# Attention scores of a two-layer AdaLN block: three fp32r products per score tile replaced by one fp32 product, with the two heads of a pair interleaved on the row halves of TensorE

### What does this kernel compute?

```python
q = apply_rotary_emb(q, cos, sin)
k = apply_rotary_emb(k, cos, sin)
scores = jnp.einsum('bhid,bhjd->bhij', q, k, preferred_element_type=jnp.float32) * scale
causal = jnp.tril(jnp.ones((seq_len, seq_len), dtype=bool))
scores = jnp.where(causal, scores, -jnp.inf)
probs = jax.nn.softmax(scores, axis=-1).astype(x.dtype)
out = jnp.einsum('bhij,bhjd->bhid', probs, v, preferred_element_type=jnp.float32).astype(x.dtype)
```

### Which lines change?

The rotated queries and keys stay as plain fp32 in `qk`, now four units deep, and the rounding on ScalarE and the subtraction on GpSimd (and the rounding of the last unit on VectorE) are gone. `scores` takes a unit instead of a head: four fp32 matmuls, the two heads in turn on row halves 0 to 63 and 64 to 127, with one semaphore increment by 2 at the end of the pair. In the loop the pair's scores stand behind both transposes of the unit before. The adds now wait for the scores that last used their buffer.

```diff
-        qk = sb("qk", [P, 2, 2 * T])
-        qk_hi = sb("qk_hi", [P, QK_DEPTH, 2 * T], F32R)
-        qk_lo = sb("qk_lo", [P, QK_DEPTH, 2 * T], F32R)
+        qk = sb("qk", [P, QK_DEPTH, 2 * T])
...
             def add_turned(u):
                 dve.wait_ge(turned_sin, u + 1)
                 dve.wait_ge(turned_cos, u + 1)
-                dve.tensor_tensor(qk[:, u % 2, :], rope_a[:, u % 2, :], rope_b[:, u % 2, :], ALU.add)\
+                if u >= QK_DEPTH:
+                    dve.wait_ge(s_ps, 2 * (u - QK_DEPTH) + 2)
+                dve.tensor_tensor(qk[:, u % QK_DEPTH, :], rope_a[:, u % 2, :], rope_b[:, u % 2, :], ALU.add)\
                    .then_inc(added_by_dve, 1)
...
-            dve.tensor_copy(qk_hi[:, (UNITS - 1) % QK_DEPTH, :], qk[:, (UNITS - 1) % 2, :]).then_inc(last_rounded, 1)
...
-            def split_qk(u):
-
-                pool.wait_ge(*(last_rounded, 1) if u == UNITS - 1 else (qk_rounded, u + 1))
-                pool.tensor_tensor(qk_lo[:, u % QK_DEPTH, :], qk[:, u % 2, :], qk_hi[:, u % QK_DEPTH, :].bitcast(F32),
-                                   ALU.subtract).then_inc(qk_split, 1)
...
-            def round_qk(u):
-                act.wait_ge(*added(u))
-                if u >= QK_DEPTH:
-                    act.wait_ge(s_ps, 2 * (u - QK_DEPTH) + 2)
-                act.activation(qk_hi[:, u % QK_DEPTH, :], qk[:, u % 2, :], ACT.Copy).then_inc(qk_rounded, 1)
...
-            def scores(h):
-                u, side = h // 2, slice((h % 2) * DH, (h % 2 + 1) * DH)
-                pe.wait_ge(qk_split, u + 1)
+            def scores(u):
+
+                pe.wait_ge(*added(u))
                 if u == UNITS - 2:
                     pe.wait_ge(swapped, UNITS)
                     pe.wait_ge(turned_cos, UNITS)
                 elif u == UNITS - 1:
-                    pe.wait_ge(exp_done, h - 3)
+                    pe.wait_ge(exp_done, 2 * u - 2)
                 elif u >= 1:
-                    pe.wait_ge(exp_done, h - 1)
-                s = score_bank(h)
-                hi, lo = qk_hi[side, u % QK_DEPTH, :], qk_lo[side, u % QK_DEPTH, :]
-                k = slice(T, T + P), slice(T, 2 * T)
-                three_products(s[:, 0:P], hi[:, 0:P], lo[:, 0:P], hi[:, k[0]], lo[:, k[0]])
-                three_products(s[:, P:3 * P], hi[:, P:T], lo[:, P:T], hi[:, k[1]], lo[:, k[1]]).then_inc(s_ps, 1)
+                    pe.wait_ge(exp_done, 2 * u)
+                for queries, keys in ((slice(0, P), slice(T, T + P)), (slice(P, T), slice(T, 2 * T))):
+                    for h in (2 * u, 2 * u + 1):
+                        side = slice((h % 2) * DH, (h % 2 + 1) * DH)
+                        pair = qk[side, u % QK_DEPTH, :]
+                        at = slice(0, P) if queries.start == 0 else slice(P, 3 * P)
+                        last = pe.matmul(score_bank(h)[:, at], pair[:, queries], pair[:, keys], start=True, stop=True)
+                last.then_inc(s_ps, 2)
...
             pe.wait_ge(uv1_split, 1)
+            pe.wait_ge(each["gated"][1], nth("gated", CHOOSE))
             scores(0)
-            pe.wait_ge(each["gated"][1], nth("gated", CHOOSE))
-            scores(1)
...
             to_d_major(ATTEND, 1, halves(bank[7]))
+            scores(1)
             for side in range(2):
-                scores(2 + side)
                 transpose_probs(side)
...
             for u in range(1, TAIL):
                 for side in range(2):
-                    scores(2 * u + 2 + side)
                     transpose_probs(2 * u + side)
+                scores(u + 1)
                 if u + AHEAD < UNITS:
                     project(u + AHEAD)
...
+            scores(TAIL + 1)
             for side in range(2):
-                scores(2 * TAIL + 2 + side)
                 transpose_probs(2 * TAIL + side)
-            for side in range(2):
-                scores(2 * TAIL + 4 + side)
+            scores(TAIL + 2)
...
-            scores(2 * TAIL + 6)
-            scores(2 * TAIL + 7)
+            scores(TAIL + 3)
```

More of the change, by code:

```diff
@@ L221, in program @@
         }
[L223 to L226, removed]
+        qk_ps, swapped, turned_cos, turned_sin, added_by_dve, added_by_pool = (
+            sem(f"attend_{n}") for n in ("qk_ps", "swapped", "turned_cos", "turned_sin", "added_by_dve", "added_by_pool"))
         oT_ps, oT_out, y_add = (sem(f"attend_{n}") for n in ("oT_ps", "oT", "y_add"))
@@ L561, in _ @@
             find_moments(GELU, 0)
-            dve.wait_ge(*added(UNITS - 1))
-            dve.wait_ge(s_ps, 2 * (UNITS - 1 - QK_DEPTH) + 2)
-            dve.tensor_copy(qk_hi[:, (UNITS - 1) % QK_DEPTH, :], qk[:, (UNITS - 1) % 2, :]).then_inc(last_rounded, 1)
             row_max(2 * TAIL + 4)
@@ L665, in add_turned @@
                 pool.wait_ge(turned_cos, u + 1)
-                pool.tensor_tensor(qk[:, u % 2, :], rope_a[:, u % 2, :], rope_b[:, u % 2, :], ALU.add)\
+                if u >= QK_DEPTH:
+                    pool.wait_ge(s_ps, 2 * (u - QK_DEPTH) + 2)
+                pool.tensor_tensor(qk[:, u % QK_DEPTH, :], rope_a[:, u % 2, :], rope_b[:, u % 2, :], ALU.add)\
                     .then_inc(added_by_pool, 1)
-            def split_qk(u):
-                pool.wait_ge(*(last_rounded, 1) if u == UNITS - 1 else (qk_rounded, u + 1))
-                pool.tensor_tensor(qk_lo[:, u % QK_DEPTH, :], qk[:, u % 2, :], qk_hi[:, u % QK_DEPTH, :].bitcast(F32),
-                                   ALU.subtract).then_inc(qk_split, 1)
             pool.wait_ge(s_attn_c, 32)
             for u in range(UNITS):
-                if u == 1:
-                    split_qk(0)
                 if u == 2:
                     find_rstd(ATTEND, 1)
-                    split_qk(1)
                 times_sine(u)
-                if u > 3:
-                    split_qk(u - 1)
                 if u in ADDED_BY_POOL:
@@ L688, in _ @@
                     find_low(pool, ATTEND, 1)
-                    split_qk(2)
                 if u in (AHEAD - 1, AHEAD + 1):
@@ L699, in _ @@
                     add_step(pool, ATTEND, 0)
-            split_qk(UNITS - 1)
             find_rstd(GELU, 0)
@@ L811, in heads_out @@
                 act.activation(oT[:, u % 2, :], weigh_bank(u)[:, 0:T], ACT.Copy).then_inc(oT_out, 1)
-            def round_qk(u):
-                act.wait_ge(*added(u))
-                if u >= QK_DEPTH:
-                    act.wait_ge(s_ps, 2 * (u - QK_DEPTH) + 2)
-                act.activation(qk_hi[:, u % QK_DEPTH, :], qk[:, u % 2, :], ACT.Copy).then_inc(qk_rounded, 1)
-            round_qk(0)
             for q in range(4):
                 v_out(0, q, bank[V_BANKS[q]][:, :], 512)
-            round_qk(1)
             for h in range(2):
@@ L832, in _ @@
             probs_out(0)
-            round_qk(2)
             probs_out(1)
@@ L840, in _ @@
                     probs_out(2 * u + side)
-                    if u == 1 and side == 0:
-                        round_qk(3)
                     exps(2 * u + 2 + side)
-                if u + AHEAD - 2 < UNITS - 1:
-                    round_qk(u + AHEAD - 2)
             heads_out(TAIL - 1)
```

### Where does the old version spend its time?

One profiled execution on the slowest core, in us unless ns is written; L12 is line 12 of the kernel. 1 busy time (PEld: TensorE's weight loads), 2 busy tenths in 40 slices (PEclk: granted clock), 3 DMA queues, 4 the chain that ended last, 5 costly groups with the idle time before them and its releaser, 6 DMA issues.

```text
span 163.2 us, 2813 instructions; the slowest of 8 cores (155.5 to 163.2 us)
## 1 busy us (share of the span) xinstructions
PE 145.5 (89%) x862; PEld 111.4 (68%) x864; DVE 124.8 (76%) x396; ACT 83.0 (51%) x247; POOL 90.2 (55%) x88
## 2 busy tenths in 40 slices
PE   6799999499699968999999699789999989979993
PEld 2464787277498745787878478578788866767783
DVE  4458269785959997949969955997688997988751
ACT  4050260271364464544568345567678846887620
POOL 4354256843604994919675451638767967505600
PEclk9999999758969995555899758999999987999999
DMA  4730599300000000000000000000000000000000
GB/s 121 183 108 0 160 262 264 100 0 0 0 0 0 0 4 2 0 0 4 0 4 0 0 0 4 0 0 2 6 0 0 0 0 4 0 2 2 4 32 32
DMA packets 3387, 5.31 MB, mean 33 GB/s; under 512 B 789, under 2 KB 2332, under 8 KB 3372
## 3 DMA queue, kind: packets, MB, share of 16 engines
q1 hardware_dynamic: 3132, 5.06, 11.2%
q0 software_dynamic: 96, 0.07, 0.2%
q10 hardware_dynamic: 144, 0.00, 0.0%
HBM read 4.86 MB, written 0.26 MB: 31 GB/s over the span
## 4 chain that ended last, share of the span: by engine, by line
PE 63%; DVE 27%; issue 3%; DMA 3%; ACT 1%; SPq 0%; POOL 0%; DVEq 0%; ACTq 0%
PE bank L879 8%; PE bank L1123 7%; PE bank L1138 6%; DVE xn L328 6%; PE bank L881 5%; PE bank L880 5%; DVE probs L506 4%; DVE probs L505 4%; PE bank L1014 3%; PE bank L1163 3%; DMA x<-in_x_dram 3%; PE bank L1076 2%; PE bank L900 2%; DVE bank L497 2%; PE bank L1083 2%
## 5 line engine op out<-in xcount | busy, mean ns | idle before, releaser
L659 POOL TENSOR_TENSOR rope_b<-rope_s,rope_tab 128x512 f32<-128x512 f32 x16 | 20.7, 1297 | 18.5 <-DVE rope_s L476 18.4
L672 POOL TENSOR_TENSOR qk_lo<-qk,qk_hi 128x512 fp32r<-128x512 f32 x16 | 21.3, 1329 | 17.4 <-ACT qk_hi L817 16.0
L792 ACT ACTIVATE probsT<-bank 128x384 f32<-128x384 f32 x32 | 15.5, 491 | 19.2 <-PE bank L1123 18.6
L1123 PE MATMUL bank<-ident,probs 128*128 128x128 f32 x96 | 19.1, 316 | 4.0 <-DVE probs L506 3.9
L879 PE MATMUL bank<-qk_hi 64*128 64x128 f32 (+1 forms) x64 | 21.3, 347 | 0.0
L495 DVE CUSTOM_DVE_ANT_0 bank<-bank,causal 128x128 f32<-128x128 f32 x32 | 9.6, 298 | 12.3 <-PE bank L881 12.2
L1138 PE MATMUL bank<-probsT,val 128*64 128x256 f32 (+1 forms) x128 | 16.4, 388 | 2.2 <-ACT probsT L792 2.2
L881 PE MATMUL bank<-qk_lo,qk_hi 64*128 64x128 f32 (+1 forms) x64 | 18.2, 291 | 0.0
L880 PE MATMUL bank<-qk_hi,qk_lo 64*128 64x128 f32 (+1 forms) x64 | 18.1, 291 | 0.0
L506 DVE TENSOR_SCALAR probs<-probs,inv 128x256 f32<-128x256 f32 x32 | 17.2, 539 | 0.0
L1123 PEld LDWEIGHTS bank<-ident,probs 128*128 128x128 f32 x96 | 10.9, 152 | 8.8 <-DVE probs L506 5.1
(11 more groups left out here) (147 smaller groups left out, 360.9 us busy)
## 6 DMA issues: line engine op xcount, KB each, us to landing
w_attn<-in_w_attn_dram SPq DMA_DIRECT2D x3, 512.0 KB, 6.7
wmod<-in_wmod_dram SPq DMA_DIRECT2D x4, 192.0 KB, 3.9
w<-in_w_dram SPq DMA_DIRECT2D x2, 256.0 KB, 5.5
rope_tab<-in_rope_dram SPq DMA_DIRECT2D x1, 512.0 KB, 8.8
woT<-in_woT_dram SPq DMA_DIRECT2D x1, 512.0 KB, 10.9
x<-in_x_dram SPq DMA_DIRECT2D x2, 128.0 KB, 3.4
out_dram<-x SPq DMA_DIRECT2D x2, 128.0 KB, 1.8
m<-in_m_dram SPq DMA_DIRECT2D x1, 128.0 KB, 3.7
```

Source lines behind the costliest of these rows:

```text
L659: pool.tensor_tensor(rope_b[:, u % 2, :], rope_s[:, u % 2, :], rope_tab[:, 2:4, :].rearrange("p a t -> p (a t)"), ALU.mult)\
L672: pool.tensor_tensor(qk_lo[:, u % QK_DEPTH, :], qk[:, u % 2, :], qk_hi[:, u % QK_DEPTH, :].bitcast(F32), ALU.subtract).then_inc(qk_split, 1)
L792: act.activation(probsT[:, h % 4, :], bank[4 + h % 2][:, 0:3 * P], ACT.Copy).then_inc(pT, 1)
L1123: last = pe.transpose(bank[4 + h % 2][:, cols], probs[:, h % 4, cols], ident[:, :])
```

### What were the times without the change?

| what | value |
|---|---|
| median time, us | 164.33 |
| the profiled execution: span of its slowest core, core 0, us | 163.2 |
| spans of all cores, us | 155.5 to 163.2 |
| mean granted TensorE clock, core 0 | 0.885 |
| TensorE matmul busy, us | 145.5 (89%) |
| VectorE busy, us | 124.8 (76%) |
| ScalarE busy, us | 83.0 (51%) |
| GpSimd busy, us | 90.2 (55%) |
| GpSimd, `qk_lo` subtraction x16, us | 21.3, mean 1.329 |
| ScalarE, `qk_hi` rounding, mean us | 0.632 |
| granted clock, 70 to 80 us | 0.57 |
| granted clock, 90 to 100 us | 0.66 |
| granted clock, 100 to 130 us | 1.00 |

### What happened to the run time?

Change in run time: +4.7%.

The change made the kernel slower: 171.18 us against 165.06 us, medians of six runs each, ratio 1.047 with a 95% interval of 1.034 to 1.061. (The ratio leaves disturbed runs out, so it lies a little above the quotient of the two medians.)

What follows compares the result with a forecast made beforehand. The prediction took a VectorE loop waiting for transposes and scores, no longer TensorE, as the bound: loop +2 us, start and tail -1.5, low clock +2, in sum +2.5 us, 166.8 us, range 157 to 175.

Steps and rivals of the forecast that it cites:

- a ring through VectorE, the transposes and the scores: Attention loop: scores wait for transposes, these for VectorE's last division, row maxima for scores; 5.6 us a unit before contention.
- The forecast of the idle: Attention loop: VectorE idles each unit for transposes 0.48, scores 0.80 and drain about 0.3, 1.6 us together.
- the pair's scores would overlap on the row halves: Scores in the loop: a pair's fp32 matmuls take 0.8 us, if the row halves overlap.
- the contention would stay: Attention loop: GpSimd's add starts behind the sine product and meets VectorE's divisions, about 1.0 us in most units.
- The sum of 6.5 us for each of eleven units: Attention loop: VectorE work 4.0, idle 1.6 and contention about 1.0 us; 11 units 71.5 us against 69.5.
- 2 us for the clock: Attention loop: TensorE idles a third of it, so a few units run at the low clock, about +2 us net.
- The start and the tail, -1.5 us: Before and behind the loop: rounding and subtraction leave the latency, about -1.5 us for both together.
- The forecast of +2.5 us, 166.8 us: Whole kernel: loop +2, start and tail -1.5, low clock +2 us; slower by over 2% had chance 0.45.
- the loop with its clock: Attention loop: +2 us from units of 6.5 us, and about +2 us net from units at the low clock.

### Why the kernel got slower, and where the prediction was right or wrong

**The main cause** of the longer time is the place of the scores. The change issues the scores of the next unit behind both transposes of this one. The last of these waits for VectorE's last division, and VectorE's next instruction, the row maxima, waits for the scores. That closes a ring, divisions, transposes, scores, row maxima and on to the next divisions, and each unit pays for every turn of it. VectorE stands still in every unit while TensorE transposes and scores: 1.51 us a unit at full clock, 19.8 us over the run against 12.2 us before. Moving that one call ahead of the transposes, all else as changed, cut the wait to 1.1 us and the kernel from 171.2 to 151.3 us. Moving the old three-product scores behind the transposes, all else as before, raised the wait to 28.2 us and the kernel from 165.6 to 178.1 us. The new form of the scores is no cost: with plain fp32, head by head in the old order, the kernel took 152.9 us. So the two halves of the change pull apart: the plain form alone gave 12.7 us, the new order took 12.5 us from the kernel with three products and 18.3 us from the one with plain fp32. Some 4 of the 12.5 us lie behind the loop, in a tail at a lower clock.

**That a ring through VectorE, the transposes and the scores, and not TensorE's work, would set the loop: right.** TensorE's busy time fell from 145.5 to 130.6 us and the kernel got longer. The forecast of the idle was 1.6 us a unit, from transposes of 0.48, scores of 0.80 and a drain of about 0.3 us; in the unit at full clock it measured 1.51 us.

**That the pair's scores would overlap on the row halves: right.** A pair took 0.85 us, and so did one head by itself. The Trainium skill says the same in "TensorEngine Tiling (Array Packing)", section Key Properties: tiles work independently and can multiply in parallel. The trace agrees, with 0.85 us for one head and 0.85 us for two. In the changed kernel these 0.85 us lie on the ring. Where the scores are off it the overlap buys nothing: with the pair's scores ahead of the transposes and with single heads in the old order the loop takes the same 60 us.

**That the contention would stay: right.** The prediction said that the subtraction would go, but that GpSimd's add would move beside the divisions and cost about 1.0 us in most units. In a unit at full clock, 110.42 to 116.81 us of the changed kernel, a division took 1.37 us beside an add of 1.27 us, and 0.35 us alone. In the pages of the profiles the 64 division instructions sum to 17.2 + 15.9 = 33.1 us before and to 19.2 + 14.0 = 33.2 us after: 21 us of GpSimd work is gone, and the divisions cost the same; those in the loop went from 24.6 to 27.4 us. Holding the add back until the divisions were done took 8.6 us of busy time off VectorE in the loop and brought the kernel to 157.7 us. So this collision is dear, but it explains little of the difference to the kernel before: VectorE's busy time in the loop rose by 2.1 us, of 11.2 us that the loop grew. The Trainium skill describes the collision in "SBUF — State Buffer", section SBUF: two separate sides: the port pair that VectorE and GpSimd share is "an exclusive lock, not a bandwidth split", which the instruction that starts first holds to its end. The trace agrees with the lock: at half the rate the division, 0.35 us alone, would take 0.7 us, an estimate, and be done well before the add; it took 1.37 us and ended 0.16 us after the add. It does not bear out the order by the starts on record: a division that started 0.02 us ahead of the add was blocked as well, and took 1.37 us.

**The sum of 6.5 us for each of eleven units: too small, and this is the step that failed.** At full clock a plain unit takes 6.39 us, as forecast. But the loop took 79.4 us, which is 7.2 us a unit, where 71.5 us were forecast. Busy time by stretch after, from scores to scores (from and to in us, length, then PE, PEld, DVE, ACT, POOL and the clock):

```profile
81.69:89.81 8.12, 5.18 (x38) 3.75 (x37) 6.19 (x18) 3.33 (x12) 2.52 (x2) 0.88 0.01 2
...
96.26:104.03 7.77, 4.71 (x38) 3.36 (x37) 6.19 (x18) 3.81 (x14) 2.53 (x2) 1.00 0.00 0
104.03:110.42 6.39, 4.72 (x37) 3.36 (x37) 4.81 (x17) 3.33 (x12) 2.54 (x2) 1.00 0.01 3
```

The last row is the plain unit. The one above it has VectorE's own add (18 VectorE instructions instead of 17) and takes 7.77 us, 1.38 us more; three of the eleven units have one, 4.1 us, and the sum left them out, though the order of VectorE's work showed them. The first has such an add and a clock of 0.88, and takes 8.12 us. Eleven plain units at full clock would be 70.3 us, and the loop is 9.1 us above them. The adds are 4.1 us of that. The six units whose clock was under 1.00 took 2.7 us more than their like at full clock; one of them had nothing of GpSimd beside its divisions, which saved it 1.0 us. The last 2.3 us lie at the ends of the loop, above all in its first unit, where at full clock GpSimd blocked a division of each head (1.35 and 1.36 us). The transposes and scores are on the ring, and at the lower level of the clock (1.2 GHz) they take longer. In the stretch of the changed kernel in which six transposes took 1.56 us and the pair's scores 1.58 us, against 0.88 us for the scores at full clock, the row is:

```profile
88.25:91.40 3.15, 3.15 (x15) 2.02 (x15) 0.57 (x3) 0.49 (x1) 0.00 (x0) 0.50 0.00 0
```

The granted clock is 0.50; TensorE had been busy for 0.23 us of the 2 us from 86 to 88 us, and then worked without a gap at that level.

The prediction allowed 2 us for the clock beside the 71.5 us, which is near the 2.7 us above; what it lacked was VectorE's own adds and the dearer first unit.

**The start and the tail, -1.5 us: too small as well.** The first copy of `oT` came at 62.9 us before and at 57.7 us after (medians of the 8 cores; 58.7 to 68.3 us and 56.5 to 62.1 us from core to core), 5 us earlier; the tail behind the loop took 26.6 and 26.3 us. The forecast was 1.5 us less for both together, for the rounding and the subtraction that go. The three other kernels with plain fp32 started early too (57 to 59 us), and the one with rounding, subtraction and the new order did not (63 us), so this goes with the plain form. Which part of that form brings it was not isolated.

**The sum.** Loop +11.2 us on the slowest cores, start -5.2 and tail -0.3 us by the medians of the cores, is +5.7 us; measured +6.1 us, 171.2 us. (In the two profiled executions the slowest cores give +11.2, -6.4 and -0.4, which is the +4.4 us between their spans of 163.2 and 167.6 us.) By the ratio of 1.047 it would be nearer +8 us. The forecast of +2.5 us, 166.8 us, had the direction and the mechanism of the ring, but the loop with its clock was put at +4 us and was 7 us more, and the start and tail were put at -1.5 us and gave 4 us more; that the two partly cancelled was luck.

### What carries over to other kernels?

Before moving work on the fullest engine, write down the ring it would join: which engine waits for it, and what it waits for of that engine. If both are in the same iteration, each unit pays the sum of the two engines' turns, and making either of them faster helps only by its own part; issued one step earlier, behind the last input it needs, the same work cost almost nothing here: VectorE waited 1.1 us for it in the whole run. When work of GpSimd is taken out, look where the work that stood behind it now lands, and whether VectorE has an instruction there that it blocks.

### What did the runs show of the hardware?

- Two matmuls in plain fp32 with 64 rows each, of 128x128 and 128x256 outputs, took 0.85 us for one head, as much as a head's six fp32r products of before, which took 0.88 us. I had taken the plain form for the cheaper one on TensorE. Alternating two heads on the row halves cost nothing on top: 0.85 us for four such matmuls.
- The adds that VectorE does itself are blocked too: with both operands in SBUF, each took 1.40 us in the mean of three beside GpSimd's sine product of 1.27 us, and 0.69 us the one time that it ran alone. In the changed kernel (start us, us):

```profile
98.61 1.27 POOL L654 TENSOR_TENSOR rope_b<-rope_s,rope_tab 128x512 f32<-128x512 f32 x1 [4.45 <-DVE rope_s L472]
...
99.03 1.40 DVE L484 TENSOR_TENSOR qk<-rope_a,rope_b 128x512 f32<-128x512 f32 x1
...
101.14 1.37 DVE L503 TENSOR_SCALAR probs<-probs,inv 128x128 f32<-128x128 f32 x1
101.16 1.26 POOL L663 TENSOR_TENSOR qk<-rope_a,rope_b 128x512 f32<-128x512 f32 x1 [1.28 <-DVE qk L484]
```

- The last two rows show that the start on record does not say who is blocked: the division of 128x128, 0.29 us alone, started 0.02 us ahead of GpSimd's add by its record, and still took 1.37 us.
